# A group's bias part and residual joined by ScalarE and GpSimd in place of one VectorE operation, with the residual one tile earlier

## The chip, the cores and the metric

The kernel runs on one Trainium2 chip, on all 8 cores at once; each core does half of one of four images, and no core waits for another. A core has five engines that take their own instructions in order and meet through semaphores: TensorE (PE; its weight loads are shown apart as PEld), VectorE (DVE), ScalarE (ACT), GpSimd (POOL) and SyncE (SP), which issues the DMAs here. SBUF is the working memory; PSUM, in eight banks, takes what TensorE writes and is read by VectorE and ScalarE. The metric is device time in microseconds (us) of the slowest core.

## What is computed

One layer on x of shape (4, 128, 128, 128): a depthwise convolution with gates, a scan and a projection with a residual, and then a mixture of experts with a residual. The change lies in the second half:

```python
x = x + conv_ref(ln_c(x), ...)           # ends in  h_final @ W_out + b_out
t = to_tokens(x)
x = t + ffn_ref(ln_t(t), router_w, router_b, expert_w, expert_b)

def ffn_ref(x, router_w, router_b, expert_w, expert_b):      # E = 8 experts, the best K = 2 of them
    probs = softmax(x @ router_w + router_b)
    top_p, top_i = top_k(probs, 2)
    top_p = top_p / sum(top_p)
    expert_out = einsum('bnd,edc->bnec', x, expert_w) + expert_b
    return einsum('bnk,bnkc->bnc', top_p, take_along_axis(expert_out, top_i))
```

So each token's result is its residual, plus the weighted biases of its two experts, plus their weighted outputs. The kernel computes all eight experts for every token and weighs them with eight weights of which six are zero.

## The kernel before

Up to about 137 us of the span a core normalises its input, runs the convolution as matmuls over channels and the gates and the scan of each chunk on ScalarE and VectorE. From then on it works in 16 **steps** (n = 0 to 15; also called groups) of four **tiles** (r = 0 to 3), each tile 128 tokens of 128 channels; a step is 128x512 elements. The order of the instructions on every engine is written out by hand: time is cut into quarters, four to a tile and sixteen to a step, and each piece of work has a number of quarters ahead of its step's first weighing at which it is issued (the constants at L396 to L402: PROJECT = 92 is 92 quarters ahead). Each engine runs over the quarters and issues what is due in them, so each piece has a fixed place in its engine's queue, and in the steady stretch one step's experts run beside pieces of up to six later steps.

For one step, in the order of the data:

- TensorE turns the scan's result (`turn_h`, L1292), ScalarE copies it to SBUF (`h_copy`, L825), TensorE multiplies it by the output weights into the PSUM bank PW (`project`, L1309 and L1310), and VectorE adds the input to it: the **residual** (L1127), which makes `x1`.
- VectorE takes statistics of x1 (L1133, L1145), ScalarE normalises it (L870), TensorE turns it (`turn_x`, L1317), ScalarE and VectorE split it into a high part (`x_high`, L838) and a low part (`x_low`, L1150) of 16 bits.
- TensorE computes the router (L1327 to L1329), VectorE finds the two best experts (L1156, L1164, L1171, L1176), compares their places with a row of numbers (the **one-hot** comparisons, L1184, two operations of 128x32) and works out the two shares (L1190, and the **second share** L1194, 128x4). GpSimd makes the eight weights of them (`spread` L624 and L626, `spread_sum` L634). ScalarE scales them (L884) and splits them with GpSimd (L890, `spread_low` L638), TensorE turns them (`turn_w`, L1337) and ScalarE copies them (`w_copy`, L843).
- TensorE multiplies the weights by the expert biases into PW, the same bank that the projection uses (`bias`, L1344). VectorE reads it, scales it and adds x1: **start_sum** (L1214), which makes the sum `acc`.
- For each tile TensorE computes the eight experts into two PSUM banks (`experts`, six matmuls, L1358 to L1360; two tiles are in flight). VectorE adds four of them, weighted, onto acc, one after the other (the **weighings**, `weigh`, L1204), and ScalarE scales the other four into SBUF (L852). GpSimd adds ScalarE's four together (`sum_pairs` L650, `sum_tiles` L657) and adds that to acc (`final`, L662); SyncE stores the result.

Who waits for whom around the change: the first weighing of a step waits for start_sum (`acc_init`). The bias matmul and the projection wait until PW has been read, that is for the residual of the projection before (`x1_ready`) and for start_sum of the bias before (`acc_init`). `spread` on GpSimd waits for the second share. acc has OD = 3 buffers, and start_sum waits for the store that last used its buffer. An SBUF tile `pj` of two buffers and a path through ScalarE and GpSimd for the residual are there in the code, but with VECTOR_STEPS = Q = 16 no step takes it.

Of the kernel before, what the change touches and what calls it, by code (L numbers as in the profile page):

```python
# [41 lines left out]
def metaformer_half_image(nc, xb, xt, xcorner, A_kernel, B_kernel, gate_A_kernel, gate_B_kernel, W_out, b_out,  # L42
# [3 lines left out]
    ALU = mybir.AluOpType  # L46
# [5 lines left out]
    Q = NPX // R  # L52
# [27 lines left out]
    with ctx:  # L80
# [6 lines left out]
        def sem(name):  # L87
            return ctx.enter_context(nc.semaphore(name))
# [210 lines left out]
        x1_ready = sem("x1_ready")  # L299
        proj_out = sem("proj_out")  # L300
        st2 = sem("st2")
# [30 lines left out]
        sum_a = sem("sum_a")  # L332
        sum_b = sem("sum_b")
        acc_init = sem("acc_init")
        out_ready = sem("out_ready")
# [4 lines left out]
        def wait_from_one(eng, s, value):  # L340

            if value > 0:
                eng.wait_ge(s, value)
# [51 lines left out]
        QUARTERS = 4  # L395
        TURN_H, H_COPY, FIX, PROJECT, RESIDUAL, STAT_A, STAT_B, MOMENTS = 109, 102, 97, 92, 86, 80, 79, 76  # L396
        PROJ_COPY = 90
        LOG_VAR, ROOT, MINUS, MEAN_ROOT, NORM_A, NORM_B, TURN_X, X_HIGH, X_LOW = 75, 72, 74, 70, 65, 62, 52, 51, 42
        ROUTER, ROUTE, LARGEST, GAP, PLACES, GAP_EXP, ONE_HOT = 33, 34, 30, 27, 24, 26, 20
        SHARE_SUM, SHARE_A, SHARE_B, SPREAD, SPREAD_SUM = 24, 21, 19, 17, 16  # L400
        W_SCALE, W_HIGH, SPREAD_LOW, TURN_W, W_COPY, BIAS, START_SUM = 14, 12, 12, 8, 9, 3, 3
        SUM_PAIRS, SUM_TILE, FINAL = -8, -12, -23  # L402
        VECTOR_STEPS = Q
        FILLERS = 38
# [14 lines left out]
        def issued(n, ahead, other):  # L419

            return min(max(n + -((ahead - other) // (R * QUARTERS)), 0), Q)
# [81 lines left out]
        def _(g):  # L503
# [135 lines left out]

            def residual(n):  # L640
                if n >= VECTOR_STEPS:
                    g.wait_ge(proj_out, n - VECTOR_STEPS + 1)
                    g.wait_ge(x2_in[n // LSTEPS], 16)
                    g.tensor_tensor(x1[:, n], pj[:, n % 2], xin[:, n], ALU.add).then_inc(x1_ready, 1)

# [39 lines left out]
            while terms < STEPS:  # L685
# [4 lines left out]
                if terms < STEPS:  # L690
# [3 lines left out]

            pieces = ((minus_mean, MINUS), (mean_root, MEAN_ROOT), (share_sum, SHARE_SUM), (residual, RESIDUAL), (fix_corner, FIX), (spread, SPREAD), (spread_sum, SPREAD_SUM), (spread_low, SPREAD_LOW),
                      (final, FINAL))
# [11 lines left out]
        def _(a):  # L708
# [117 lines left out]

            def proj_copy(n):
                if n >= VECTOR_STEPS:
                    a.wait_ge(wout_done, n + 1)

                    wait_from_one(a, x1_ready, n - 1)
                    a.activation(pj[:, n % 2], PW, ACT.Copy).then_inc(proj_out, 1)

# [59 lines left out]
            def gap_exp(n):  # L893
# [4 lines left out]
                      (x_high, X_HIGH), (gap_exp, GAP_EXP), (w_scale, W_SCALE), (w_high, W_HIGH), (w_copy, W_COPY),  # L898
                      (proj_copy, PROJ_COPY))
            for u in TURNS:  # L900
# [7 lines left out]
        def _(v):  # L908
# [214 lines left out]
            def residual(n):  # L1123
                if n < VECTOR_STEPS:
                    v.wait_ge(wout_done, n + 1)
                    v.wait_ge(x2_in[n // LSTEPS], 16)
                    v.tensor_tensor(x1[:, n], PW, xin[:, n], ALU.add).then_inc(x1_ready, 1)  # L1127

# [78 lines left out]

            def start_sum(n):

                v.wait_ge(pb_done, n + 1)  # L1210
                if n >= OD:

                    v.wait_ge(out_sent[n % OD], 16 * (n // OD))
                v.scalar_tensor_tensor(out=acc[:, n % OD], in0=PW, scalar=sc[:, SEB:SEB + 1], in1=x1[:, n],  # L1214
                                       op0=ALU.mult, op1=ALU.add).then_inc(acc_init, 1)

            pieces = ((x_low, X_LOW), (residual, RESIDUAL), (first_stat, STAT_A), (second_stat, STAT_B),
                      (moments, MOMENTS), (route, ROUTE), (largest, LARGEST), (share_gap, GAP),
                      (places, PLACES), (one_hot, ONE_HOT), (first_share, SHARE_A),
                      (second_share, SHARE_B), (start_sum, START_SUM))  # L1220
            for u in TURNS:
# [8 lines left out]
        def _(p):  # L1230
# [63 lines left out]

            def projection_read(steps):

                if steps > VECTOR_STEPS:
                    p.wait_ge(proj_out, steps - VECTOR_STEPS)
                else:
                    wait_from_one(p, x1_ready, steps)  # L1300

            def project(n):
                p.wait_ge(hT_ready, n + 1)
                wait_from_one(p, hT_fixed, sum(1 for q in CORNER_STEPS if q <= n))

                projection_read(n)
                wait_from_one(p, acc_init, issued(n, PROJECT, BIAS))
                for r in range(R):
                    p.matmul(PW[:, r], ones3[:, :], brow[:, :], start=True, stop=False)  # L1309
                    ins = p.matmul(PW[:, r], hT[:, r], wf[:, :], start=False, stop=True)  # L1310
                ins.then_inc(wout_done, 1)
# [27 lines left out]
            def bias(n):  # L1339
                p.wait_ge(wTs_ready, n + 1)  # L1340

                projection_read(issued(n, BIAS, PROJECT))
                wait_from_one(p, acc_init, n)
                p.matmul(PW, wTs[:, :], bblk[:, :, :], start=True, stop=True).then_inc(pb_done, 1)  # L1344
# [101 lines left out]
```

## Time and profile before

| | |
|---|---|
| time before | 311.34 us, median of 3 runs (309.42 to 313.06) |
| the profiled execution | 310.16 us; span of its slowest core (core 4) 308.6 us, of the others 304.0 to 307.2 us |
| busy on core 4, whole span | PE 234.7 us (76%), DVE 251.1 (81%), ACT 234.0 (76%), POOL 174.4 (56%) |
| 200 to 210 us, busy of 10 us | PE 9.24, DVE 9.62, ACT 8.76, POOL 7.61, granted clock 1.00 |
| 270 to 280 us, busy of 10 us | PE 7.88, DVE 9.19, ACT 6.69, POOL 7.15, granted clock 1.00 |

The time of an execution is a little longer than the span of its slowest core. A busy share says how much of a stretch an engine was at work, not that it sets the pace: records of instructions that follow each other overlap by some hundredths of a microsecond, so an engine that waits 0.1 or 0.2 us now and then can look full. A line of the timeline is: start, length, engine, source line, operation, output and inputs with their shapes; "x2" joins two instructions that follow each other, and a bracket at the end is the idle time before it and what ended that.

### The profile page before, as it was taken

How to read it: one execution, taken by the hardware profiler on the slowest of the kernel's cores; microseconds unless marked ns; L12 is line 12 of the kernel's file. 1: busy time of each engine (PE TensorE's matmuls, PEld its weight loads, DVE VectorE, ACT ScalarE, POOL GpSimd, SP SyncE). 2: the span in 40 equal slices, each digit the busy share in tenths (PEclk: the TensorE clock that was granted, in tenths of full speed). 3: DMA queues.
4: the chain of work that ended last, by engine and by line, in shares of the span. 5: the costliest groups of instructions: out<-in, count | busy, mean ns of one | idle time of the engine just before them, and what ended most of it. 6: DMA issues, size and time to landing. Idle time of an engine off the chain costs nothing.

```text
span 308.6 us, 9168 instructions; the slowest of 8 cores (304.0 to 308.6 us)
## 1 busy us (share of the span) xinstructions
PE 234.7 (76%) x2243; PEld 152.0 (49%) x2243; DVE 251.1 (81%) x992; ACT 234.0 (76%) x654; POOL 174.4 (56%) x374
## 2 busy tenths in 40 slices
PE   0004567577999999977889999999998897778770
PEld 0002222236999999636765555455555453333220
DVE  2869899992277998954698999999999999989871
ACT  2387889982599899963788898898888888867651
POOL 8800000009999883160144677867767867877774
PEclk9999955999999999995899999999999999999998
DMA  6973321540566662294000001001000100100010
GB/s 160 279 201 118 100 67 40 187 153 3 168 207 200 226 207 92 50 313 186 1 3 1 3 35 37 35 36 37 17 21 34 39 34 35 37 36 20 23 63 34
DMA packets 13314, 27.31 MB, mean 89 GB/s; under 512 B 4601, under 2 KB 6159, under 8 KB 13263
## 3 DMA queue, kind: packets, MB, share of 16 engines
q1 hardware_dynamic: 13263, 26.74, 27.3%
q8 instruction: 19, 0.31, 0.4%
q14 instruction: 32, 0.26, 0.3%
HBM read 21.81 MB, written 4.93 MB: 87 GB/s over the span
## 4 chain that ended last, share of the span: by engine, by line
DVE 32%; issue 27%; PE 18%; ACT 12%; DMA 3%; SPq 2%; POOL 2%; DVEq 2%; POOLq 1%; ACTq 0%
DVE work L1204 13%; PE PS L1283 8%; DVE stats L994 3%; DMA hs<-xb 3%; DVE mi L1176 3%; DVE XN L1037 2%; PE PS L1310 2%; ACT work L801 2%; DVE stats L1133 2%; PE PS L1248 1%; ACT work L870 1%; ACT work L783 1%; PE PS L1249 1%; PE PS L1292 1%; POOL work L650 1%
## 5 line engine op out<-in xcount | busy, mean ns | idle before, releaser
L1204 DVE SCALAR_TENSOR_TENSOR work<-PS,wsel,work 128x128 f32<-128x128 f32 x256 | 85.6, 342 | 10.6 <-PE PS L1360 2.2
L852 ACT ACTIVATE work<-PS,wsel 128x128 f32<-128x128 f32 x256 | 80.2, 371 | 16.3 <-PE PS L1360 15.1
L1358 PE MATMUL PS<-weh,XN 128*128 128x512 f16 x128 | 48.3, 378 | 12.8 <-DVE work L1204 12.3
L1283 PE MATMUL PS<-toep,XN 128*128 128x48 f16 (+1 forms) x1152 | 54.3, 212 | 1.6 <-DVE XN L1042 1.6
L1283 PEld LDWEIGHTS PS<-toep,XN 128*128 128x128 f16 x1152 | 54.2, 100 | 1.9 <-issue 1.9
L1360 PE MATMUL PS<-weh,XN 128*128 128x512 f16 x128 | 48.4, 378 | 0.0
L1359 PE MATMUL PS<-wel,XN 128*128 128x512 f16 x128 | 48.4, 378 | 0.0
L650 POOL TENSOR_TENSOR work<-work 128x512 f32<-128x512 f32 x32 | 40.6, 1269 | 3.0 <-ACT work L852 3.0
L534 POOL MEMSET cga<- 128x49 f32 x1 | 0.1, 140 | 54.8 <-ACT cxT L771 54.8
L1248 PE MATMUL PS<-XN,perm 128*128 128x512 f16 x40 | 19.3, 483 | 13.0 <-DVE XN L1037 6.0
L870 ACT ACTIVATE work<-XN,nmr,rstd 128x128 f32<-128x128 f32 x64 | 28.1, 509 | 0.0
L1358 PEld LDWEIGHTS PS<-weh,XN 128*128 128x128 f16 x128 | 12.3, 96 | 32.0 <-issue 24.0
L1310 PE MATMUL PS<-wf,work 128*128 128x128 f32 x128 | 26.0, 328 | 0.0
L994 DVE BATCH_NORM_STATS2 stats<-hs 128x6 f32<-128x128 f32 x85 | 17.5, 276 | 8.1 <-DMA hs<-xb 8.0
L657 POOL TENSOR_TENSOR work<-work 128x256 f32<-128x256 f32 x32 | 23.3, 727 | 0.8 <-POOL work L650 0.8
L1310 PEld LDWEIGHTS PS<-wf,work 128*128 128x128 f32 x128 | 21.7, 212 | 2.3
L1101 DVE SCALAR_TENSOR_TENSOR hs<-work 128x512 f32<-128x512 f32 (+1 forms) x19 | 21.9, 1164 | 1.1 <-ACT work L805 1.1
L662 POOL TENSOR_TENSOR work<-work 128x512 f32<-128x512 f32 x16 | 20.2, 1265 | 0.6 <-POOL work L657 0.4
L1360 PEld LDWEIGHTS PS<-weh,XN 128*128 128x128 f16 x128 | 12.4, 97 | 15.2
L1078 DVE TENSOR_SCALAR work<-work 128x512 f32<-128x512 f32 x16 | 8.8, 549 | 13.6 <-ACT work L778 13.5
L732 ACT ACTIVATE hs<-hs,nmr,rstd 128x128 f32<-128x128 f32 x47 | 19.8, 590 | 0.0
L1249 PE MATMUL PS<-XN,perm 128*128 128x448 f16 x40 | 18.8, 470 | 0.0
(157 smaller groups left out, 553.0 us busy)
## 6 DMA issues: line engine op xcount, KB each, us to landing
toep<-tap_table SPq DMA_DIRECT2D x64, 169.8 KB
hs<-xb SPq DMA_DIRECT2D x10, 512.0 KB, 6.6
XN<-xt SPq DMA_DIRECT2D x8, 512.0 KB, 9.7
y<-work SPq DMA_DIRECT2D x16, 256.0 KB, 2.0
raw<-expert_w SPq DMA_DIRECT2D x1, 512.0 KB
tap_table<-toep SPq DMA_DIRECT2D x2, 238.0 KB, 5.2
hs<-xb SPq DMA_DIRECT2D x1, 320.0 KB, 3.5
tap_table<-work SPq DMA_DIRECT2D x16, 14.9 KB, 1.9
```

The costliest lines, as they stand in the source:

```text
L650: g.tensor_tensor(two[:, :, 0:2 * C], two[:, :, 0:2 * C], two[:, :, 2 * C:4 * C], ALU.add).then_inc(sum_a, 1)
L657: g.tensor_tensor(ysum[:, r:r + 2], two[:, :, 0:C], two[:, :, C:2 * C], ALU.add).then_inc(sum_b, 1)
L852: ins = a.activation(ys[:, r, e * C:(e + 1) * C], PY[2 * (r % 2) + 1][:, e * C:(e + 1) * C], ACT.Copy, scale=wsel[:, n % TD, r, HALF + e:H ...
L870: ins = a.activation(xc[:, n % 2, r], x1[:, n, r], ACT.Identity, scale=rstd[:, n % 4, r:r + 1], bias=nmr[:, n % 2, r:r + 1])
L994: ins = v.bn_stats(stats[:, k % 2, b], xload[:, k % XB, b])
L1204: v.scalar_tensor_tensor(out=acc[:, n % OD, r], in0=PY[2 * (r % 2)][:, e * C:(e + 1) * C], scalar=wsel[:, n % TD, r, e:e + 1], in1=acc[:, ...
L1248: p.matmul(odd_bank(q), pair, XN[:, chans, :, rb * WB:rb * WB + PAIRS], start=True, stop=False)
L1283: ins = p.matmul(into[:, :, :, lo:hi], XN[:, c, xl, s * WB:s * WB + NBLK], taps[:, :, :, u:u + hi - lo, wl], start=t == 0, stop=t == len(t ...
L1310: ins = p.matmul(PW[:, r], hT[:, r], wf[:, :], start=False, stop=True)
L1358: p.matmul(bank, hi, wh[s], start=True, stop=False)
L1359: p.matmul(bank, hi, wl[s], start=False, stop=False)
L1360: ins = p.matmul(bank, lo, wh[s], start=False, stop=True)
```

## The change

- VectorE's `start_sum` is gone. ScalarE now copies the bias part out of PW, scaled, into `pj` (`bias_copy`, with a scale for each partition, 5 quarters ahead), and GpSimd adds pj and x1 to make acc (`start_sum`, 4 quarters ahead).
- The bias matmul on TensorE is issued 5 quarters ahead instead of 3, that is before the experts of the fourth tile instead of after them and after `turn_x`.
- The residual stays on VectorE and is issued 90 quarters ahead instead of 86, one tile earlier: behind `x_low` and before the last weighing of the second tile, where it stood in the third tile.
- PW now is free for the next matmul when ScalarE's copy is done (`bias_out`), not when the sum is started.
- The unused path for the residual is taken out (`proj_copy`, `projection_read`, VECTOR_STEPS).

```diff
-        TURN_H, H_COPY, FIX, PROJECT, RESIDUAL, STAT_A, STAT_B, MOMENTS = 109, 102, 97, 92, 86, 80, 79, 76
-        PROJ_COPY = 90
+        TURN_H, H_COPY, FIX, PROJECT, RESIDUAL, STAT_A, STAT_B, MOMENTS = 109, 102, 97, 92, 90, 80, 79, 76
...
-        W_SCALE, W_HIGH, SPREAD_LOW, TURN_W, W_COPY, BIAS, START_SUM = 14, 12, 12, 8, 9, 3, 3
+        W_SCALE, W_HIGH, SPREAD_LOW, TURN_W, W_COPY, BIAS, BIAS_COPY, START_SUM = 14, 12, 12, 8, 9, 5, 5, 4
...
 @block.gpsimd
+            def start_sum(n):
+                g.wait_ge(bias_out, n + 1)
+                g.wait_ge(x1_ready, n + 1)
+                if n >= OD:
+                    g.wait_ge(out_sent[n % OD], 16 * (n // OD))
+                g.tensor_tensor(acc[:, n % OD], pj[:, n % 2], x1[:, n], ALU.add).then_inc(acc_init, 1)
...
 @block.scalar
+            def bias_copy(n):
+                a.wait_ge(pb_done, n + 1)
+                wait_from_one(a, acc_init, n - 1)
+                a.activation(pj[:, n % 2], PW, ACT.Copy, scale=sc[:, SEB:SEB + 1]).then_inc(bias_out, 1)
...
 @block.vector
-            def start_sum(n):
-                v.wait_ge(pb_done, n + 1)
-                if n >= OD:
-                    v.wait_ge(out_sent[n % OD], 16 * (n // OD))
-                v.scalar_tensor_tensor(out=acc[:, n % OD], in0=PW, scalar=sc[:, SEB:SEB + 1], in1=x1[:, n],
-                                       op0=ALU.mult, op1=ALU.add).then_inc(acc_init, 1)
...
 @block.tensor
             def project(n):
...
-                projection_read(n)
-                wait_from_one(p, acc_init, issued(n, PROJECT, BIAS))
+                wait_from_one(p, x1_ready, n)
+                wait_from_one(p, bias_out, issued(n, PROJECT, BIAS))
...
             def bias(n):
...
-                projection_read(issued(n, BIAS, PROJECT))
-                wait_from_one(p, acc_init, n)
+                wait_from_one(p, x1_ready, issued(n, BIAS, PROJECT))
+                wait_from_one(p, bias_out, n)
```

## Rows read from the trace of the kernel before

**Rows 1.** Chain of waits, 130 to 309 us: start, length, engine, tile, line.

```profile
254.03 0.34 DVE work L1204
...
295.02 0.35 DVE work L1204
```

**Rows 2.** Timeline of VectorE, one step between 199 and 209 us.

```profile
199.76 0.35 DVE L1204 SCALAR_TENSOR_TENSOR work<-PS,wsel,work 128x128 f32<-128x128 f32 x1
...
203.08 0.68 DVE L1150 TENSOR_TENSOR XN<-PS,XN 128x512 f16<-128x512 f32 x1
...
203.68 0.80 DVE L1204 SCALAR_TENSOR_TENSOR work<-PS,wsel,work 128x128 f32<-128x128 f32 x2
...
204.94 0.79 DVE L1204 SCALAR_TENSOR_TENSOR work<-PS,wsel,work 128x128 f32<-128x128 f32 x2
...
205.65 0.68 DVE L1127 TENSOR_TENSOR XN<-PS,XN 128x512 f32<-128x512 f32 x1
...
206.25 0.34 DVE L1204 SCALAR_TENSOR_TENSOR work<-PS,wsel,work 128x128 f32<-128x128 f32 x1
...
206.83 0.28 DVE L1184 TENSOR_TENSOR oh<-iota,mi 128x32 f32<-128x32 f32 x2
...
207.03 0.34 DVE L1204 SCALAR_TENSOR_TENSOR work<-PS,wsel,work 128x128 f32<-128x128 f32 x1
...
207.29 0.15 DVE L1194 TENSOR_TENSOR w<-eg,w 128x4 f32<-128x4 f32 x1
...
207.36 0.74 DVE L1214 SCALAR_TENSOR_TENSOR work<-PS,sc,XN 128x512 f32<-128x512 f32 x1
...
208.02 0.34 DVE L1204 SCALAR_TENSOR_TENSOR work<-PS,wsel,work 128x128 f32<-128x128 f32 x1
...
208.47 0.84 DVE L1204 SCALAR_TENSOR_TENSOR work<-PS,wsel,work 128x128 f32<-128x128 f32 x2
```

**Rows 3.** Timeline of TensorE, the same step.

```profile
199.80 0.38 PE L1358 MATMUL PS<-weh,XN 128*128 128x512 f16 x1
...
204.17 0.38 PE L1358 MATMUL PS<-weh,XN 128*128 128x512 f16 x1 [0.23 <-DVE work L1204]
...
206.58 0.38 PE L1344 MATMUL PS<-bblk,wTs 96*128 96x512 f16 x1 [0.53 <-DVE XN L1127]
...
207.25 0.38 PE L1358 MATMUL PS<-weh,XN 128*128 128x512 f16 x1
```

**Rows 4.** Timeline of ScalarE, the same step.

```profile
204.09 0.27 ACT L843 ACTIVATE wTs<-PS 96x128 f16<-96x128 f16 x1 [0.62 <-PE PS L1337]
...
205.14 0.70 ACT L825 ACTIVATE work<-PS,eps_h 128x512 f32<-128x512 f32 x1
...
205.71 0.90 ACT L852 ACTIVATE work<-PS,wsel 128x128 f32<-128x128 f32 x3
...
206.46 0.63 ACT L838 ACTIVATE XN<-PS 128x512 f16<-128x512 f32 x1
```

**Rows 5.** Timeline of GpSimd, the same step.

```profile
207.65 0.24 POOL L624 TENSOR_TENSOR wt<-oh,w 128x32 f32<-128x32 f32 x1 [1.01 <-DVE w L1194]
...
208.04 1.27 POOL L650 TENSOR_TENSOR work<-work 128x512 f32<-128x512 f32 x1
```

**Rows 6.** Waits, 163 to 305 us: engine, line, releaser; total us, times, longest.

```profile
POOL wcat L638 <- ACT wcat L890: 20.9, 15, 3.5
```

**Rows 7.** Timelines of GpSimd and VectorE, near 100 and 261 us.

```profile
99.30 2.79 POOL L569 TENSOR_TENSOR wel<-raw,weh 128x1024 f16<-128x1024 f32 x1
...
100.84 1.79 DVE L1092 SCALAR_TENSOR_TENSOR work<-work 128x512 f32<-128x512 f32 x1
...
261.10 0.73 POOL L657 TENSOR_TENSOR work<-work 128x256 f32<-128x256 f32 x1
...
261.60 0.38 DVE L1184 TENSOR_TENSOR oh<-iota,mi 128x32 f32<-128x32 f32 x2
```

**Rows 8.** Line L1092's instructions: duration in ns, min/median/max.

```profile
L1092 DVE SCALAR_TENSOR_TENSOR work<-work x7: 692/693/1794, 86.0 to 127.2; 128x512 f32<-128x512 f32 x7
```

More of the change, by code:

```diff
@@ L299, in metaformer_half_image @@
         x1_ready = sem("x1_ready")
-        proj_out = sem("proj_out")
         st2 = sem("st2")
@@ L333, in metaformer_half_image @@
         sum_b = sem("sum_b")
+        bias_out = sem("bias_out")
         acc_init = sem("acc_init")
@@ L400, in metaformer_half_image @@
         SHARE_SUM, SHARE_A, SHARE_B, SPREAD, SPREAD_SUM = 24, 21, 19, 17, 16
-        W_SCALE, W_HIGH, SPREAD_LOW, TURN_W, W_COPY, BIAS, START_SUM = 14, 12, 12, 8, 9, 3, 3
+        W_SCALE, W_HIGH, SPREAD_LOW, TURN_W, W_COPY, BIAS, BIAS_COPY, START_SUM = 14, 12, 12, 8, 9, 5, 5, 4
         SUM_PAIRS, SUM_TILE, FINAL = -8, -12, -23
-        VECTOR_STEPS = Q
         FILLERS = 38
@@ L638, in spread_low @@
                 g.tensor_tensor(wcat[:, 1], wscl[:, :], wcat[:, 0], ALU.subtract).then_inc(wcat_ready, 1)
[L640 to L644, printed above, removed]
+            def start_sum(n):
[4 more added lines that the diff above has]
+                g.tensor_tensor(acc[:, n % OD], pj[:, n % 2], x1[:, n], ALU.add).then_inc(acc_init, 1)
             def sum_pairs(n, r):
@@ L693, in _ @@
             corner(g.tensor_scalar(fac[:, BW - KS:BW, BH - KS:BH], turned, 1.0 / F0, None, ALU.mult))
-            pieces = ((minus_mean, MINUS), (mean_root, MEAN_ROOT), (share_sum, SHARE_SUM), (residual, RESIDUAL), (fix_corner, FIX), (spread, SPREAD), (spread_sum, SPREAD_SUM), (spread_low, SPREAD_LOW),
+            pieces = ((minus_mean, MINUS), (mean_root, MEAN_ROOT), (share_sum, SHARE_SUM), (start_sum, START_SUM), (fix_corner, FIX), (spread, SPREAD), (spread_sum, SPREAD_SUM), (spread_low, SPREAD_LOW),
                       (final, FINAL))
@@ L825, in h_copy @@
                 a.activation(hT, PT, ACT.Identity, bias=eps_h[:, 0:1]).then_inc(hT_ready, 1)
[L827 to L832, printed above, removed]
+            def bias_copy(n):
+                a.wait_ge(pb_done, n + 1)
+                wait_from_one(a, acc_init, n - 1)
+                a.activation(pj[:, n % 2], PW, ACT.Copy, scale=sc[:, SEB:SEB + 1]).then_inc(bias_out, 1)
             def x_high(n):
@@ L898, in _ @@
                       (x_high, X_HIGH), (gap_exp, GAP_EXP), (w_scale, W_SCALE), (w_high, W_HIGH), (w_copy, W_COPY),
-                      (proj_copy, PROJ_COPY))
+                      (bias_copy, BIAS_COPY))
             for u in TURNS:
@@ L1123, in residual @@
             def residual(n):
[L1124 to L1127, printed above, removed]
+                v.wait_ge(wout_done, n + 1)
+                v.wait_ge(x2_in[n // LSTEPS], 16)
+                v.tensor_tensor(x1[:, n], PW, xin[:, n], ALU.add).then_inc(x1_ready, 1)
             def stat(n, r0, r1):
@@ L1219, in _ @@
                       (places, PLACES), (one_hot, ONE_HOT), (first_share, SHARE_A),
-                      (second_share, SHARE_B), (start_sum, START_SUM))
+                      (second_share, SHARE_B))
             for u in TURNS:
@@ L1293, in turn_h @@
                 ins.then_inc(t1_done, 1)
[L1295 to L1300, printed above, removed]
             def project(n):
```

## The prediction

> **What bounds the kernel now.** I read the busy shares by slice first (they show the stages), then the chain of waits, then the timeline of one step engine by engine, then the waits. From about 163 us on the kernel runs 16 steps of four tiles. A step has 16 weighings on VectorE (L1204), four to a tile; I call them w0 to w15 and give times from w0 of the step at 199.76 [rows 2]. The chain's weighing right behind the old addition stands at 208.02, 254.03 and 295.02 [rows 1, 2]: five steps of 9.20 us, then five of 8.20, in which no projection is left to do.
>
> VectorE looks full in this stretch, but a loop over two engines sets the 9.2. The residual starts at +5.89 (205.65), TensorE's bias matmul waits 0.53 for it and starts 0.93 after the residual's start (206.58), the router follows, the experts of the next step's first tile start 0.67 after the bias (207.25), and the next w0 starts 1.70 later, at 208.95 (the second of the pair at 208.47) [rows 2, 3]. 5.89 + 0.93 + 0.67 + 1.70 = 9.19. Bias and projection share one PSUM bank (PW), so the late residual holds the bias, and the bias holds the experts queued behind it.
>
> **What the change takes off VectorE.** The old addition holds its place for 0.66 (207.36 to 208.02), but w14 also needs w13 of its own tile, 0.45 after that one's start (pair at 204.94: 0.79 less a weighing's 0.34). w13 starts at 207.03, so w14 can start at 207.48: 0.54 gained, not 0.66. The residual costs 0.60 wherever it stands. Moved ahead of w7 it no longer fills the gap between w10 and w11: 0.19 lost (0.45 where 0.26 would do, the spacing from w13 at 207.03 to the independent operation at 207.29). w8 and the next w0 belong to new tiles and waited for experts: they started 0.46 and 0.48 after their neighbours instead of 0.26, so 0.42 is waiting that can go. VectorE alone would then turn a step in 9.19 - 0.54 + 0.19 - 0.42 = 8.42 [rows 2]. Its new places are: residual +3.92, w7 4.52, w9 5.58, w11 6.48, the two one-hot comparisons (L1184) 7.06, w13 7.26, second share (L1194) 7.52, w14 7.71, next w0 8.42.
>
> **TensorE's new loop.** The bias now stands ahead of the fourth tile's experts and still waits for the residual: 3.92 + 0.93 = 4.85. From the fourth tile's experts to the next step's first ones TensorE has 207.25 - 204.17 - 0.53 = 2.55 of work [rows 3]; behind the bias this puts those experts at 7.40 at the latest and w0 at 9.10. The 0.53 is counted from the end of a record, while transposes give way before theirs ends, so up to 0.3 can come off. This loop gives 8.8 to 9.1; I take 8.9.
>
> **Where the addition goes.** ScalarE's scaled copy of 128x512 out of PSUM is not in the trace. Bounds: 0.63 for the copy without a pointer operand (L838), 0.70 for the one with a pointer bias and f32 output (L825) [rows 4]; the new one has a pointer scale and f32 output, so 0.70. GpSimd's addition of two SBUF tiles of 128x512 is what L650 does: 1.27 [rows 5]. Both have room: ScalarE waits 0.62 ahead of L843 [rows 4], GpSimd 1.01 ahead of L624 and 20.9 / 15 = 1.39 ahead of L638 [rows 5, 6]. Queued behind the copy on ScalarE are w12 and the high part; behind the addition on GpSimd are the corner fix, L624 and the pair sums; w0 waits for the addition.
>
> Its start: L843 ran at +4.33 in a step whose second tile's experts began at +0.04 (199.80) [rows 3, 4]. Where VectorE sets the pace these begin 0.49 after the start of w15 (as 204.17 follows the weighing at 203.68), so at -0.26 + 0.49 = +0.23, and L843 runs at 4.52. w11 on ScalarE follows 1.62 later (205.71 less 204.09), the copy 0.25 behind it (three weighings take 0.88): 6.39 to 7.09. A hand-over between engines costs 0.15 to 0.21 (207.44, where the second share ends, to 207.65), so the addition runs from about 7.25 to 8.52 and w0 could go at about 8.7. If that were all, the step would be 8.9.
>
> **The collision.** VectorE and GpSimd hold each other up when both read two SBUF tensors. L1092 on VectorE (two SBUF inputs) takes 0.69 as a rule; the one at 100.84 took 1.79 and ended 0.54 after a 2.79 us GpSimd operation of 99.30 had ended (102.09): it stood until then [rows 7, 8]. In the steps themselves the comparisons at 261.60, begun while GpSimd's L657 of 261.10 ran on to 261.83, took 0.38 for the pair instead of 0.28 (206.83) [rows 2, 7]. The Trainium skill, "SBUF — State Buffer", section "Who interferes with whom", says this as a rule: a VectorE instruction with two SBUF inputs and a GpSimd one that reads SBUF exclude each other for the whole instruction, whoever starts first. The trace agrees with it. The weighings have one input in PSUM and keep their 0.34 beside any GpSimd work. But the comparisons and the second share have both inputs in SBUF, and they stand at 7.06 and 7.52, just where the addition starts. Before, GpSimd idled there, since L624 waits for that second share.
>
> With the addition at 7.25 the comparisons get through and the second share does not: it passes at about 8.5, w14 goes at 8.5, and the next w0 0.71 later (208.95 - 0.22 - 208.02): 9.1 to 9.25. I take 9.17 against 9.20. Over nine steps this is -0.3.
>
> **The ends.** In the later steps GpSimd's idle time is smaller: 9.2 less its waits of 2.4, less three small operations of a step's front half at about 0.2 (as L624), is 6.2 of work, 7.4 with the addition. L624 now also waits for the second share held up behind that addition (0.15 + 0.21), and L638 still waits for ScalarE's answer, for which I leave 0.4 to 0.7 of the 1.39: 8.2 to 8.5 against 8.20; without the hold-up 8.0. Over five steps -1 to +1.5; I take 0. At the first step the way from bias to w0 grows by 0.70 + 0.15 + 1.27 - 0.74 = 1.4 once; the bias is issued earlier and the first w0 also waits for its experts, so 0 to 1.4, and I take 0.3. In the run-up the residual waits ahead of the index search instead of behind it; counted at nothing, since VectorE idles there, up to 0.4 if not.
>
> Sum: -0.3 + 0 + 0.3 = 0. The profiled execution took 310.16, 1.2 under the median of 311.34; I set the same change against the median: 311.3.
>
> **Rivals.**
> 1. The hold-up does not bite: operations of 4 and 32 elements slip past, or the addition starts after 7.6, behind the second share. Then TensorE's loop rules: nine steps of 8.9 give -2.7, the later five 8.0, -1.0, the start +0.3: -3.4, so 307.9 (306.5 with the loop at 8.75). For it: the gain of 0.54 is real, and the comparisons' delay seen in the steps is only 0.10. Against it: the 1.79 of L1092.
> 2. Slower: the addition takes the port before the comparisons' second half, at some 7.1 instead of 7.25 (a copy of 0.63 and a quick hand-over do it). Then they stand until 8.35 and w0 comes 1.35 after them (8.42 - 7.06): 9.5 to 9.6. Nine steps give +3.2, the later ones +0.5 to +1: 315. It decides within 0.15 us of my estimate; but a step that long starts the next addition late again, which pushes it back towards my case.
> 3. The added work makes ScalarE or GpSimd the bound outright: not in the long steps, where a copy of 0.6 and an addition of 1.23 (its spacing) fit into the waits counted above; in the later ones it is part of my +1.5.
>
> **Numbers.** My case 0.48, rival 1 0.30, rival 2 with 3 0.22. About 1% (3.1 us) is what a measurement of this kernel can tell from no change. My case is within 1% (309.3 to 313.3 by its bounds), rival 1 mostly over 1% faster, rival 2 mostly over 1% slower; I keep a twentieth of each for the middle and the other way round: faster 0.30, same 0.48, slower 0.22. The range reaches into both: 306.8 to 314.5.
>
> **What would show it.** Right: the second share reads about 1 us instead of 0.15, w14 follows it, L624's wait for it is all but gone, the bias's wait for the residual no longer holds the first tile's experts, and the step stays near 9.2. Rival 1: the second share stays at 0.15 and the step falls to 8.9 or less. Rival 2: the comparisons read 0.5 or more and the step passes 9.4. My places are wrong if the addition starts well off +7.25, if the copy is not 0.70, or if the bias waits for L843's copy and not for the residual.

## The result: 3.4% slower, 9.2 us of it in the stretch of the weighings

| | before | after |
|---|---|---|
| median on the same chip | 311.07 us (309.42 to 313.06, 4 runs) | 321.00 us (318.47 to 322.75, 4 runs) |
| profiled execution; span of its slowest core | 310.16; 308.6 us | 322.54; 321.0 us |
| first to last weighing, per core | 139.4 to 140.1 us, median 139.5 | 148.6 to 148.7 us, median 148.7 |

The ratio of the times is 1.0345, with a 95% interval from 1.0194 to 1.0496. The prediction of 311.3 us and its range (306.8 to 314.5) missed: the side that came is that of rival 2, and its price there, 315 us, was far too small (a loss of 3.7 us where 9.9 were measured).

The last row of the table is what the rest goes by. The start of the first weighing differs from core to core by several us with the run-up; the time from there to the last one is the same on all eight cores of either kernel within 0.7 us. It is called **the stretch** below, and it is 9.2 us longer. All values for it are medians over the eight cores of a kernel's one profiled execution. It is read from the instructions of the weighing's line (times in ns, then first and last start), first in the kernel after (core 0):

```profile
L1203 DVE SCALAR_TENSOR_TENSOR work<-PS,wsel,work x256: 315/349/352, 166.4 to 315.0; 128x128 f32<-128x128 f32 x128
```

and in the kernel before (core 4):

```profile
L1204 DVE SCALAR_TENSOR_TENSOR work<-PS,wsel,work x256: 315/342/352, 163.1 to 302.6; 128x128 f32<-128x128 f32 x128
```

A weighing itself costs what it did (0.35 us); more stands between them. The chain of waits of after, which answers to [rows 1], shows the weighing behind the comparisons in two steps that follow each other, 9.79 us apart:

```profile
204.25 0.34 DVE work L1203
...
214.04 0.34 DVE work L1203
```

The nine steps from the comparisons at 173.57 to those at 261.98 took 9.82 us each (before 9.18: 170.18 to 252.84), the next four, to 298.19, 9.05 each (before 8.35). VectorE's timeline of one step of after, to be held against [rows 2]:

```profile
212.49 0.35 DVE L1203 SCALAR_TENSOR_TENSOR work<-PS,wsel,work 128x128 f32<-128x128 f32 x1
212.75 1.36 DVE L1183 TENSOR_TENSOR oh<-iota,mi 128x32 f32<-128x32 f32 x2
214.04 0.34 DVE L1203 SCALAR_TENSOR_TENSOR work<-PS,wsel,work 128x128 f32<-128x128 f32 x1
214.30 0.15 DVE L1193 TENSOR_TENSOR w<-eg,w 128x4 f32<-128x4 f32 x1
```

The two comparisons take 1.36 us where they took 0.28, and the second share keeps its 0.15; in the nine long steps of all cores the pair reads 1.12 to 1.43. The prediction had it the other way round. GpSimd's timeline says what stands beside them [rows 5]:

```profile
212.78 1.29 POOL L645 TENSOR_TENSOR work<-raw,XN 128x512 f32<-128x512 f32 x1 [0.40 <-ACT raw L832]
214.03 0.20 POOL L615 TENSOR_TENSOR work<-work,fac 128x4 f32<-128x4 f32 x1
214.65 0.24 POOL L622 TENSOR_TENSOR wt<-oh,w 128x32 f32<-128x32 f32 x1 [0.42 <-DVE w L1193]
```

The new addition starts 0.03 us after the first comparison; the second comparison, an operation of 0.14 us, ends when the addition ends. The profile counts its standing as busy time. The rest of the step on TensorE and ScalarE, for [rows 3, 4]:

```profile
215.44 0.38 PE L1341 MATMUL PS<-weh,XN 128*128 128x512 f16 x1 [0.72 <-DVE work L1203]
...
219.35 0.22 PE L1320 MATMUL PS<-ident,wcat 128*96 128x128 f16 x1
220.35 0.38 PE L1327 MATMUL PS<-bblk,wTs 96*128 96x512 f16 x1 [0.78 <-ACT wTs L843]
```

```profile
219.72 0.27 ACT L843 ACTIVATE wTs<-PS 96x128 f16<-96x128 f16 x1 [0.82 <-PE PS L1320]
...
221.60 0.71 ACT L832 ACTIVATE raw<-PS,sc 128x512 f32<-128x512 f32 x1
```

Here is a second thing: the bias (L1327), now ahead of the fourth tile's experts, waits 0.78 us for `w_copy` (L843), which itself starts 0.37 us after TensorE's turning of the weights. In [rows 3] the bias waited for the residual. The waits of after (165 to 318 us; total us, times, longest) name this wait 13 times:

```profile
PE PS L1341 <- DVE work L1203: 16.3, 23, 1.3
POOL wcat L636 <- ACT wcat L890: 10.9, 15, 3.0
PE PS L1327 <- ACT wTs L843: 10.8, 13, 1.3
...
POOL wt L622 <- DVE w L1193: 7.3, 14, 0.7
POOL work L645 <- ACT raw L832: 6.7, 10, 1.2
```

(In two more steps the profile puts the bias's wait down to the residual. But in 14 of the 16 steps, these two among them, the bias starts 0.36 us after the end of L843; before, it started 0.25 after the end of the residual in all ten steps in which the profile shows that wait.)

So two suspects: GpSimd's addition that holds up VectorE's small operations (theory 1 in most of the expectations), and the bias that is too early. The rivals: the added work and hand-overs of ScalarE and GpSimd themselves.

### The profile page after: what moved, and what is told of

It is laid out like the page before. It is cut to its first block, busy times and chain, and to the rows that moved or that the text cites. A ratio compares the mean times of both kernels' runs of the same rounds, so it can differ in the third digit from the quotient of the medians.

```text
span 321.0 us, 9230 instructions; the slowest of 8 cores (313.2 to 321.0 us)
## 1 busy us (share of the span) xinstructions
PE 236.4 (74%) x2243; PEld 154.7 (48%) x2243; DVE 256.7 (80%) x976; ACT 244.1 (76%) x670; POOL 194.8 (61%) x390
## 4 chain that ended last, share of the span: by engine, by line
DVE 30%; issue 26%; PE 23%; ACT 11%; DMA 3%; SPq 2%; DVEq 2%; POOL 1%; POOLq 0%; ACTq 0%
DVE work L1203 11%; PE PS L1273 7%; DVE stats L994 3%; PE PS L1341 3%; DMA hs<-xb 3%; PE PS L1293 3%; PE PS L1343 3%; PE PS L1342 3%; DVE XN L1037 2%; ACT work L802 2%; DVE stats L1132 1%; ACT work L784 1%; ACT work L870 1%; DVE XN L1126 1%; DVE mi L1175 1%
## 5 line engine op out<-in xcount | busy, mean ns | idle before, releaser
L1203 DVE SCALAR_TENSOR_TENSOR work<-PS,wsel,work 128x128 f32<-128x128 f32 x256 | 84.7, 343 | 14.8 <-PE PS L1343 6.4
L1293 PE MATMUL PS<-wf,work 128*128 128x128 f32 x128 | 26.7, 334 | 0.0
L645 POOL TENSOR_TENSOR work<-raw,XN 128x512 f32<-128x512 f32 x16 | 20.4, 1277 | 6.8 <-ACT raw L832 6.7
L658 POOL TENSOR_TENSOR work<-work 128x256 f32<-128x256 f32 x32 | 23.3, 727 | 1.1 <-POOL work L651 1.1
```

The costliest lines, as they stand in the source:

```text
L658: g.tensor_tensor(ysum[:, r:r + 2], two[:, :, 0:C], two[:, :, C:2 * C], ALU.add).then_inc(sum_b, 1)
L1203: v.scalar_tensor_tensor(out=acc[:, n % OD, r], in0=PY[2 * (r % 2)][:, e * C:(e + 1) * C], scalar=wsel[:, n % TD, r, e:e + 1], in1=acc[:, ...
```

## The experiments

**e4: the extra addition alone.** The kernel before, unchanged but for a GpSimd addition of 128x512 that nobody waits for; its result is not used.

```diff
+        EXTRA = 4
+            def extra(n):
+                g.wait_ge(x1_ready, n + 1)
+                g.tensor_tensor(pj[:, n % 2], x1[:, n], x1[:, n], ALU.add)
```

> The kernel before with one more GpSimd operation per step, an addition of x1 to itself into the unused pj, 128x512, where the change has its addition (4 quarters ahead); nobody waits for it and its result is not used. Theory 1: it meets the comparisons, the pair reads 0.9 to 1.2 us instead of 0.28, the step grows from 9.18 to 9.9 or more, first to last weighing to 146 to 150 us. Theory 2: spread, which stands behind it, starts later by 0.3 at most, since GpSimd idled there for 1.0: step 9.2 to 9.3, 140 to 141 us. Theory 3: no change, 139.7 us.

Stretch 145.7 us, 6.2 more than before, a little under theory 1's 146 to 150; ratio of the times 1.0226 (1.0137 to 1.0316). VectorE's timeline of the long step with the longest hold-up (the others read 0.45 to 0.80), and GpSimd's below it:

```profile
207.36 0.90 DVE L1189 TENSOR_TENSOR oh<-iota,mi 128x32 f32<-128x32 f32 x2
```

```profile
207.02 1.04 POOL L649 TENSOR_TENSOR raw<-XN 128x512 f32<-128x512 f32 x1
```

The comparisons end 0.2 us after the addition does (208.06), where before they ran 0.28 in all. In the last four steps, where the two start within 0.2 us of each other, they read 1.06 to 1.27. An operation on whose result nothing depends costs two thirds of what the whole change costs.

**e5: only writing in its place.** The same, with two fills in place of the addition.

```diff
-                g.tensor_tensor(pj[:, n % 2], x1[:, n], x1[:, n], ALU.add)
+                for half in range(2):
+                    g.memset(pj[:, half], 0.0)
```

> The kernel before with two GpSimd fills of a 128x512 tile a step, at the place where e4 has its addition; they read nothing, and nobody reads what they write. They tell the reading of SBUF from mere time in GpSimd's queue. Theory 1 (GpSimd's reads of SBUF hold up a comparison until the read is over): the pair of comparisons stays at 0.28 to 0.30 us, and the stretch from the first weighing to the last at 139 to 141 us, as before (139.7), though GpSimd is as busy as in e4. Theory 2 (time in GpSimd's queue, whatever the operation does): 144 to 146 us, as e4 (145.7), with comparisons that are as long as there or spread and sums that come late. If the fills hold the comparisons up like the addition did, it is not reading but any use of the memory by GpSimd.

Stretch 139.5 us, as before; its two whole times, 311.80 and 313.04 us against a median of 310.13, give no interval. GpSimd's timeline and VectorE's of one step:

```profile
218.43 0.99 POOL L649 MEMSET raw<- 128x512 f32 x2
```

```profile
218.84 0.28 DVE L1189 TENSOR_TENSOR oh<-iota,mi 128x32 f32<-128x32 f32 x2
```

Comparisons that begin and end inside the fills' 0.99 us take 0.28. About as much time of GpSimd as in e4 costs nothing here; what costs in e4 is that its operation reads SBUF.

**e12: the addition out of the way.** e4 again, issued elsewhere.

```diff
-        EXTRA = 4
+        EXTRA = 12
```

> e4 again, the kernel before with an extra GpSimd addition of 128x512 that nobody waits for, but issued at 12 in place of 4: in the gap ahead of the low part of the weights (L638), where GpSimd waits 1.3 us for ScalarE and VectorE has no operation that reads only SBUF but maxima and statistics. e5's fills took 0.99 us a step and not the addition's 1.27, so it is still open whether GpSimd's longer time is a cost too. Theory 1 (it is the meeting with the comparisons alone): comparisons 0.28 us, stretch 139 to 141 us (before 139.7, e4 145.7). Theory 2 (GpSimd's time, wherever it stands): 143 to 146 us.

Stretch 139.5 us, ratio 0.9989 (0.9933 to 1.0044). GpSimd's timeline, and what VectorE did meanwhile:

```profile
208.53 1.04 POOL L649 TENSOR_TENSOR raw<-XN 128x512 f32<-128x512 f32 x1
```

```profile
208.81 0.36 DVE L1169 MAX8 mx<-lg 128x8 f32<-128x8 f32 x4
209.09 0.59 DVE L1209 SCALAR_TENSOR_TENSOR work<-PS,wsel,work 128x128 f32<-128x128 f32 x2
```

The maxima (one tensor in SBUF) and the weighings (one input in PSUM) run beside the addition at their usual 0.36 and 0.59. The same operation costs 6.2 us in one place and nothing in another. This addition reads one tile twice and takes 1.04 us; the change's reads two and takes 1.27 to 1.30.

**e3: the moves alone.** The kernel before with residual and bias at their new places and the joint addition still on VectorE.

```diff
-        ... RESIDUAL, ... = 109, 102, 97, 92, 86, 80, 79, 76
+        ... RESIDUAL, ... = 109, 102, 97, 92, 90, 80, 79, 76
-        ..., BIAS, START_SUM = 14, 12, 12, 8, 9, 3, 3
+        ..., BIAS, START_SUM = 14, 12, 12, 8, 9, 5, 3
```

> The kernel before with the two moves alone: residual 90 quarters ahead instead of 86, bias 5 instead of 3; the sum is started by VectorE as before. Theory 1: the moves take the residual out of the loop over TensorE, VectorE alone needs 8.42 + 0.54 = 8.96, so the step is 9.0 to 9.1 and first to last weighing 137.5 to 138.5 us. Theory 3 (the moves cost): step above 9.2, stretch above 140 us.

Stretch 142.3 us, ratio 1.0117 (1.0024 to 1.0210): a cost where theory 1 expected a gain. No comparison was held up in the long steps. Its waits (165 to 305 us; the bias is L1344 here):

```profile
POOL wt L624 <- DVE w L1194: 17.8, 14, 1.7
...
PE PS L1344 <- ACT wTs L843: 10.9, 14, 0.8
```

The bias waits for the turned weights' copy, as in after: in 15 of the 16 steps it starts 0.36 us after the copy's end.

**e6: the residual alone.** The first line of that diff without the second.

> The kernel before with the residual at 90 in place of 86 and nothing else. e3 moved residual and bias together and cost 2.4 us of stretch (142.2 against 139.7). Theory 1 (the bias is what costs, since TensorE waits for the turned weights' copy ahead of the fourth tile's experts; the residual's move takes a wait away from VectorE): stretch 137.0 to 139.7, time 307 to 310. Theory 2 (the residual's move costs by itself): 141 to 142.5 us, time 311 to 313.

Stretch 137.7 us, 1.8 less than before, nine steps of 8.99 us. The whole time shows no difference (0.9970, 0.9925 to 1.0014; 10 and 13 runs). TensorE's timeline:

```profile
206.00 0.38 PE L1358 MATMUL PS<-weh,XN 128*128 128x512 f16 x1 [0.63 <-DVE work L1204]
...
207.73 0.38 PE L1344 MATMUL PS<-bblk,wTs 96*128 96x512 f16 x1
```

The bias's wait of [rows 3] is gone, and a part of it is back as a wait of the fourth tile's experts for the weighing that now stands behind the residual. Against e3, this prices the earlier bias: 142.3 - 137.7 = 4.6 us.

**e7: the addition back on VectorE, the rest as after.** ScalarE's scaled copy and both moves stay.

```diff
-                g.tensor_tensor(acc[:, n % OD], pj[:, n % 2], x1[:, n], ALU.add).then_inc(acc_init, 1)
+                v.tensor_tensor(acc[:, n % OD], pj[:, n % 2], x1[:, n], ALU.add).then_inc(acc_init, 1)
```

> The kernel after with the addition done by VectorE (from the two operands in SBUF, at its old place 3) in place of GpSimd; the scaled copy of ScalarE and the moves stay. Theory 1 (two causes: GpSimd's addition holds up comparisons, and the earlier bias waits on TensorE): the comparisons are back at 0.28 us, and the stretch is e3's, 142 to 144 us. Theory 2 (the hand-over from TensorE over ScalarE's copy to the addition is the loop that sets the step, wherever the addition is): 147 to 149 us, as after (148.6), with the first weighing waiting for the addition.

Stretch 141.9 us, ratio 1.0102 (1.0030 to 1.0174), comparisons 0.28 to 0.29 in the long steps. That is e3 within 0.4: with the addition on VectorE, the copy on ScalarE and its hand-over cost nothing, and having GpSimd do the addition costs 148.7 - 141.9 = 6.8 us.

**e1, e2: VectorE's operations elsewhere.** After with the comparisons two quarters earlier, and with comparisons and both shares earlier.

```
e1: ONE_HOT 20 -> 22
e2: ONE_HOT 20 -> 24, SHARE_A 21 -> 22, SHARE_B 19 -> 21
```

> The changed kernel with the one-hot comparisons issued 22 quarters ahead instead of 20, behind the weighing w10 instead of w12, and nothing else. Theory 1 (GpSimd's addition of two SBUF tensors holds VectorE's operations with two SBUF inputs): the comparisons are through before the addition starts and the pair reads 0.28 to 0.35 us instead of 1.36; the second share now stands in the addition's way and reads up to 1 us instead of 0.15; the step falls from 9.80 to about 9.4 and the stretch from the first to the last weighing from 148.6 to about 145 us. Theory 2 (the longer queue of GpSimd, spread behind the addition, sets the step): the step stays at 9.8, the comparisons only wait somewhere else. Theory 3 (the earlier bias on TensorE, waiting for the weights' copy of ScalarE, sets it): 9.8 too.

> The changed kernel with the comparisons right behind the index search (24 quarters ahead), the first share 22 and the second 21 ahead, so that none of VectorE's operations with two SBUF inputs should meet the addition. Theory 1: comparisons 0.3, second share 0.15 us, step 8.9 to 9.0, first to last weighing 136 to 138 us (before the change 139.7), time 1 to 1.5% under the kernel before. Theory 2: step 9.5 or more, since spread still stands behind the addition. Theory 3: 9.8.

e1: 145.4 us, steps of 9.3, close to theory 1. In the long steps the second share is now held to the addition's end (0.60 to 0.85 us), and so, for less, are the comparisons, beside GpSimd's `sum_tiles` (L658; mostly 0.57). The ratio of the times is 1.0320 (1.0230 to 1.0410). e2: 153.2 us, some 16 us over what was expected, and slower than after (ratio 1.0535, 1.0452 to 1.0618). VectorE's and GpSimd's timelines of e2:

```profile
221.16 0.93 DVE L1183 TENSOR_TENSOR oh<-iota,mi 128x32 f32<-128x32 f32 x2 [0.17 <-DVE mi L1175]
...
223.37 0.62 DVE L1193 TENSOR_TENSOR w<-eg,w 128x4 f32<-128x4 f32 x1
```

```profile
221.32 0.73 POOL L658 TENSOR_TENSOR work<-work 128x256 f32<-128x256 f32 x1
222.71 1.27 POOL L645 TENSOR_TENSOR work<-raw,XN 128x512 f32<-128x512 f32 x1 [0.66 <-ACT raw L832]
```

The comparisons moved away from the addition into `sum_tiles` (L658), and the share (0.15 by itself) into the addition: the one ends at 223.98, the other at 223.99. GpSimd is busy for 61% of after's span; a place free of one such operation may lie in the next.

**e8: the bias late.** After with the bias and the copy back at 3, the addition at 2.

```diff
-        ..., BIAS, BIAS_COPY, START_SUM = 14, 12, 12, 8, 9, 5, 5, 4
+        ..., BIAS, BIAS_COPY, START_SUM = 14, 12, 12, 8, 9, 3, 3, 2
```

> The kernel after with the bias back at its old place 3 (the copy at 3, the addition at 2). TensorE then issues the fourth tile's experts ahead of the bias, so VectorE's 12th weighing and the comparisons come some 0.4 to 0.8 us earlier, and the addition comes later by the experts' 1.3 us. Theory 1: the comparisons are ahead of the addition and stay at 0.28 us, and it is the second share or the first weighing that meets it: held up or waiting by up to 1 us; stretch 143 to 147 us. Theory 2 (the loop from the addition over the held-up operation, the experts, the turned weights and the bias back to the addition settles at the same length wherever the addition falls): 148 to 150 us.

Stretch 151.0 us, outside theory 1's 143 to 147 and over theory 2's 148 to 150; its two whole times, 323.92 and 329.98 us, give no interval. Comparisons (0.28) and share (0.15) are not held up; the first weighing of a step waits instead (waits, 165 to 312 us):

```profile
POOL work L645 <- ACT raw L832: 21.3, 16, 2.3
DVE work L1203 <- POOL work L645: 19.1, 16, 1.8
```

So a late bias is no way out for this change, and the early one costs 4.6 us by e3 and e6, with the sum on VectorE.

**e10: the weights turned earlier**, to take that wait away.

```diff
-        ..., TURN_W, ... = 14, 12, 12, 8, 9, 5, 5, 4
+        ..., TURN_W, ... = 14, 12, 12, 9, 9, 5, 5, 4
```

> The kernel after with the turning of the weights at 9 in place of 8: TensorE issues it ahead of the third tile's experts, so that ScalarE's copy (L843) runs beside them and the bias has nothing to wait for. The wait of TensorE for that copy, 0.78 us a step, goes. Theory 1 (the hold-up of about 1.07 us is added to VectorE's own 8.42 us a step): the comparisons are still held up, the step goes from 9.8 to about 9.5 us, stretch 143 to 146 us. Theory 2 (the step is a loop over TensorE and the copies, so all of the 0.78 us comes out of it): step about 9.0, stretch 137 to 141 us. If the stretch stays at 148 us, the wait on the copy is not on the path of the kernel after.

Stretch 152.0 us: neither theory (ratio 1.0467, 1.0371 to 1.0564). The bias no longer waits for the copy; TensorE waits ahead of the turning, for GpSimd's low part, and about as long in total (waits, 165 to 312 us):

```profile
PE PS L1320 <- POOL wcat L636: 10.4, 14, 1.5
```

In eight of the nine long steps it is the second share that is held now (1.01 to 1.13 us on the slowest core), with the comparisons at 0.28. That is the meeting which the prediction foresaw, and still the steps take 9.8 us, not 9.17 (with the turning moved as well).

**e9, e11: comparisons with a single tensor.** After with each comparison of 128x32 as four of 128x8 that take one tensor and a column; e11 has e10's edit too. The marked experts are the same as long as no two values of a row are equal. A wait that keeps the values until they are compared is part of the edit and not shown here, as in e13.

```diff
...
-                    ins = v.tensor_tensor(o[:, :, :], iota8[:, :, :],
-                                          mi[:, :, j:j + 1].broadcast_to([128, R, E]), ALU.is_equal)
+                    for r in range(R):
+                        ins = v.tensor_scalar(o[:, r], lg[:, r], mx[:, r, j:j + 1], None, ALU.is_equal)
```

> The kernel after with the two comparisons of 128x32 (two tensors of SBUF each) as eight of 128x8 that compare the router's values with a column of their maxima: one tensor of SBUF and one value for each partition. They mark the same experts as long as no two values of a row are equal. Theory 1 (an operation of VectorE with two tensors in SBUF waits for the end of GpSimd's addition, one with a single tensor doesn't): none of the eight lasts over 0.2 us though they overlap the addition; together they take 0.5 to 0.8 us in place of 0.28. They end later by that, so the second share, which has two tensors, may come before the addition is over and be held by up to 0.5 us: stretch 143 to 147 us. Theory 2 (GpSimd's addition holds up whatever VectorE operation reads only SBUF): one of the eight takes 1.1 to 1.3 us, and the stretch stays at 148 us or over.

> The kernel after with both edits, the one-tensor comparisons of e9 and the early turning of the weights of e10. If the two causes are all there is (a hold-up of VectorE by GpSimd's reads, and the bias that waits on TensorE), this is below before's 139.7 us: VectorE's own 8.42 us a step and 0.3 to 0.5 us for the longer comparisons, stretch 133 to 139 us, time 304 to 309 us. If a third cost is in the change (the hand-over over ScalarE's copy, GpSimd's busy time of about 8.4 us a step), the stretch stays over 140 us.

160.8 and 167.6 us (ratios 1.0794, 1.0690 to 1.0899, and 1.0928, 1.0855 to 1.1001): both missed, and theory 2 of e9 held. The line's instructions in e9 (core 1):

```profile
L1185 DVE TENSOR_SCALAR oh<-lg,mx x128: 217/219/1324, 156.5 to 309.0; 128x8 f32<-128x8 f32 x128
```

The longest stands for the whole addition (1.32 us), like a two-tensor operation, and the eight together took 2.27 us in a step. Neither kernel takes the hold-up away, so e11 says nothing on whether the two causes are all there is.

**e13: time off VectorE.** e6 with the comparisons on the values themselves (two tensors of 128x32, as before) and without the search for indices, under the same condition on equal values. The 0.92 us of the expectation adds up records that overlap. In e6 the search holds VectorE from 206.03 to the next weighing at 206.59, which is 0.56 us a step, about the 0.54 that the change was after.

```diff
...
-                    ins = v.tensor_tensor(o[:, :, :], iota8[:, :, :],
-                                          mi[:, :, j:j + 1].broadcast_to([128, R, E]), ALU.is_equal)
+                    ins = v.tensor_tensor(o[:, :, :], lg[:, :, :],
+                                          mx[:, :, j:j + 1].broadcast_to([128, R, E]), ALU.is_equal)
...
-                      (places, PLACES), (one_hot, ONE_HOT), (first_share, SHARE_A),
+                      (one_hot, ONE_HOT), (first_share, SHARE_A),
```

> e6 (the kernel before with the residual at 90) with the two comparisons made on the router's values and their maxima (two tensors of 128x32 as before) and without the search for the indices of the maxima (L1175 of the kernel after, 0.92 us a step on VectorE), which nothing else uses; the result differs only where two values of a row are equal. It takes 0.9 us a step off VectorE without a hold-up and without work for other engines, what the change wanted to do with its addition of 0.54. Theory 1 (VectorE's own time sets the step once the residual is ahead): 0.5 to 0.9 us in most steps, stretch 126 to 133 us against e6's 137.7, time 298 to 305 us. Theory 2 (TensorE's loop over the weights' copies and the bias sets it at 8.8 to 9.1, so that time taken off VectorE is worth little): 135 to 138 us. A comparison that now meets the second pair sum on GpSimd, 0.7 us long, would be held up to its end and put the result between.

Stretch 137.4 us against e6's 137.7, as theory 2 had it; the time is 307.27 us, ratio to before 0.9895 (0.9786 to 1.0004). Half a microsecond a step taken off VectorE, with nothing held up in the long steps, is worth 0.3 us in all. TensorE's timeline:

```profile
201.21 0.38 PE L1359 MATMUL PS<-weh,XN 128*128 128x512 f16 x1 [0.72 <-DVE work L1205]
```

What counts there is when a certain weighing comes (here the one behind the residual), not how much VectorE does in a step. In both kernels that weighing starts 4.51 to 4.52 us after the first of its step in most long steps, and the fourth tile's experts, which TensorE begins after it, end at +6.45 (e6) and +6.46 (e13). The weighing that needs them comes at +6.82 and +6.70, so most of the 0.56 becomes waiting. Of all kernels run, e6 and e13 have the shortest stretch, about 2 us under before; in the whole time neither gain is certain.

## Why the prediction was wrong

The 9.2 us come apart by differences between kernels: the residual's move -1.8 (e6 against before), the earlier bias +4.6 (e3 against e6), ScalarE's copy with the join still on VectorE -0.4 (e7 against e3), the addition on GpSimd +6.8 (after against e7). That such an addition costs by the hold-up is shown by e4, e5 and e12 together, for one of 1.04 us in the kernel before. With the change's own addition the hold-up was moved (e1, e2, e10), or taken away at the price of another wait (e8); no run takes it away alone, so that all of the 6.8 are its work is not shown. By its steps:

**What bounds the kernel, and the residual.** The loop through the residual was right: with the residual alone moved, the step fell from 9.18 to 8.99.

**"TensorE's new loop": the first step that failed.** It let the bias wait for the residual (+4.85) and took 8.9. The bias waited for `w_copy`, until +5.15 (200.76 less 195.61, the step's first weighing); the residual had ended at 200.20. Of the order "turning, copy, bias" with nothing of TensorE's between the first and the last, the prediction used only the first two (it placed L843 at +4.52) and not that the bias must follow it: behind the copy's 0.27 and the hand-over there is no +4.85. With this, steps of e3 and e7 take 9.26 and 9.21 instead of 8.9, so there was no gain from which the hold-up could be paid. The last line of the prediction named this wait as one that would make it wrong.

**"What the change takes off VectorE".** That 0.54 could come off VectorE's own order is not refuted, but e13 shows what such time is worth once the residual is ahead: 0.56 a step brought 0.3 us over the whole stretch.

**"Where the addition goes".** The prices were right: copy 0.71 (0.70 foreseen), addition 1.27 to 1.30 (1.27), and the copy stood where it was foreseen (+6.40 for 6.39). The later places slipped: addition at +7.38 (7.25 foreseen), since the hand-over to it took 0.27 and not 0.15 to 0.21, and comparisons at +7.35 (7.06). The comparisons slipped more, since the weighing ahead of them waited for the experts behind the late bias (0.30 late). The 0.19 us of lead that was to carry them through became 0.03.

**"The collision": the step that decided.** The mechanism was there, with the right length: held to the end of the addition. But "the comparisons get through and the second share does not" was the wrong operation. It mattered in e1, whose steps with a held share, and comparisons held for less, take 9.3; but it is not the whole error, as e10 has the foreseen meeting and steps of 9.8. Rival 2 priced the step with held comparisons at 9.5 to 9.6; 9.82 was measured. It let an early addition (7.1) hold them until 8.35; what came was late comparisons and an addition that ended at +8.66, and that 0.3 is the difference. The Trainium skill, "SBUF — State Buffer", section "Who interferes with whom", also says that an operation of GpSimd that only writes does not contend with VectorE's second input, and that a `tensor_scalar` can run in a mode with two ports and is then shut out too. Both agree here: e5's comparisons beside the fills took 0.28, and e9's one-tensor comparison 1.32. Whether e9's stood by that mode, or by the column of maxima that it reads too, no run here tells.

**"Which pushes it back towards my case": wrong.** The prediction thought that a long step makes the next addition late and so ends the meeting. In after it makes everything late alike. From the end of one addition (214.07) the way leads over the released weighings, TensorE's experts (215.44, waiting for them), TensorE's work without a gap to the turned weights (219.35), L843 (219.72), ScalarE's queue without a gap to its copy (221.60) and on to the next addition at 222.58: 8.51 us, and 1.29 of addition make 9.80, the step. The bias is no link of that way, having ended at 220.73, before the copy's turn came; it sets when the fourth tile's experts, and with them the comparisons, come. The held-up engine paces the operation that holds it up, so the meeting repeats. e10 fits: with one wait for L843 removed, another took its place.

**"The ends".** Taken as 0. The later steps took 9.05 instead of 8.35, 2.8 us over four of them; their comparisons stood too (pairs of 0.70 to 1.20 us). The prediction's own bounds for these steps, 8.2 to 8.5, were too narrow: they counted what GpSimd has to do, and not that VectorE's comparisons stand there as well.

**Chances.** That the step stays near 9.2 had 0.48, the side that came 0.22 with "decides within 0.15 us". Two places each worked out over some ten rows are not known to 0.15 us; on such a margin the two cases deserved about equal chances.

## What to carry to other kernels

Before work goes to GpSimd, list the places where it reads SBUF and the small VectorE operations with two SBUF inputs that stand there: an operation of 0.14 us can stand for the whole of the other's time, and a place that is free (e12) makes the same work cost nothing. An operation that is moved ahead on an in-order engine has to be checked against everything that makes its input, the other engine's copy included, not only against the wait that it had before. And where the engines wait for each other in a ring, a collision need not drift away: here it repeated in every long step.

## What was not expected of the hardware

- A comparison with one tensor and one column in SBUF (`tensor_scalar`, 128x8 f32) stood beside GpSimd's addition like one with two tensors (1.32 us in place of 0.22), while maxima over one tensor kept their time beside GpSimd's reads (e12: four in 0.36).
- Two fills of 128x512 on GpSimd (0.99 us) did not touch comparisons that ran inside them (0.28).
- GpSimd's addition of a tile to itself took 1.04 us, of two different tiles 1.27 to 1.30.
- Standing counts as busy: VectorE's busy time over the span rose from 251.1 to 256.7 us although an operation of 0.74 us a step was taken from it.
